# Moving layer-norm statistics on VectorE and pairing products with V in a fused transformer kernel

## The edit

On VectorE, the sum of squares of the second tile and the second row maximum are issued ahead of the layer-norm statistics; before, the statistics came first, then the row maximum, and the sum of squares was the last work of the pass. On TensorE, the products with V for the first token half (t = 0) are written in pairs, rows 64 to 127 and rows 0 to 63 of the output one after the other for each head, as for t = 1; the products for rows 0 to 63, which contracted over 64 partitions in a loop of their own, now contract over all 128.

```diff
@@ attend
                     for h in range(half, HEADS, 2):
                         cols = slice(DH * h, DH * h + DH)
-                        last = nc.tensor.matmul(bank_o[64:P, cols], probsT[:, SLOT[h], 64:P],
-                                                (V1 if t else V0)[:, cols], start=True, stop=True)
-                        if t == 1:
-                            last = nc.tensor.matmul(bank_o[0:64, cols], probsT[:, SLOT[h], 0:64], Vmix[:, cols],
-                                                    start=True, stop=True)
-                if t == 0:
-                    for h in range(HEADS):
-                        cols = slice(DH * h, DH * h + DH)
-                        last = nc.tensor.matmul(bank_o[0:64, cols], probsT[0:64, SLOT[h], 0:64], V0[0:64, cols],
-                                                start=True, stop=True)
+                        nc.tensor.matmul(bank_o[64:P, cols], probsT[:, SLOT[h], 64:P],
+                                         (V1 if t else V0)[:, cols], start=True, stop=True)
+
+                        last = nc.tensor.matmul(bank_o[0:64, cols], probsT[:, SLOT[h], 0:64],
+                                                (Vmix if t else V0)[:, cols], start=True, stop=True)
                 last.then_inc(s_o_ps[t], 1)
@@ VectorE, body
                 if norm:
                     norm_statistics(b)
+                if exists(u):
+                    sum_squares(u, 1)
+                if exists(p):
+                    row_max(p, 1)
                 if exists(o) and not ending(u):
                     statistics(o)
                 if exists(p):
-                    row_max(p, 1)
                     normalize_o(p, 0)
@@ VectorE, body
                 if exists(p):
                     add_attention(p, 0)
-                if exists(u):
-                    sum_squares(u, 1)
                 if norm:
                     norm_output(b)
```

## What the kernel has to compute

```python
q = l2norm(q) * qs; k = l2norm(k) * ksc
q, k = rotary_xpos(q, k)
o = local_attention(q, k, v)      # softmax(8 q k^T, masked) v, by windows
x = x + o @ wo
h = shift_token(x)                # second half of the features comes from the token before
mu = h.mean(-1, keepdims=True); var = h.var(-1, keepdims=True)
h = (h - mu) / jnp.sqrt(var + 1e-05) * lg + lb
h = h @ w1 + b1
a, g = jnp.split(h, 2, axis=-1)
x = x + (a * gelu(g)) @ w2 + b2
```

## The kernel as it stood

| | |
|---|---|
| median of three executions | 475.76 us |
| profiled execution: time, span | 478.31 us, 476.5 us |
| TensorE busy, share of span | 400.5 us, 84% |
| VectorE busy, share of span | 400.1 us, 84% |
| ScalarE busy, share of span | 312.7 us, 66% |
| GpSimd busy, share of span | 252.4 us, 53% |
| sum of squares (`ss`), one | 1212 ns |
| row maximum (`smax`), one | 1213 ns |
| products with V, pair half / last 16 of the first token half, one each | 225 ns, overlapping |

### Profiler output for the unedited kernel

How to read it: one execution, slowest core, us unless ns; L and a number is a source line. 1 busy time by engine, 2 the same in 40 slices (tenths; PEclk the granted TensorE clock), 3 DMA queues, 4 the chain that set the end, 5 groups by cost and what they waited for, 6 DMA issues and landing times. The chain is left out here.

```text
span 476.5 us, 12971 instructions
## 1 busy us (share of the span) xinstructions
PE 400.5 (84%) x4296; PEld 331.1 (69%) x4296; DVE 400.1 (84%) x959; ACT 312.7 (66%) x871; POOL 252.4 (53%) x194
## 2 busy tenths in 40 slices
PE   1556866697989999999999999998989898998854
PEld 0445653476777878787878878786878787877744
DVE  1899937889898988989898989897999999996654
ACT  1443233466768878787787978796777777877521
POOL 0350107858464748474748475657484848573110
PEclk9966557799999999999999999999999999999887
DMA  8720022001041101011120111310202020101000
GB/s 184 243 70 1 16 52 77 1 35 48 27 103 40 49 34 50 33 50 47 36 71 29 60 38 44 103 45 30 66 27 66 27 66 27 57 29 57 7 17 23
DMA packets 28088, 24.82 MB, mean 52 GB/s; under 512 B 9589, under 2 KB 21023, under 8 KB 28063
## 3 DMA queue, kind: packets, MB, share of 16 engines
q1 hardware_dynamic: 28063, 24.50, 17.7%
HBM read 5.97 MB, written 1.05 MB: 15 GB/s over the span
## 5 line engine op out<-in xcount | busy, mean ns | idle before, releaser
L912 ACT ACTIVATE probs<-banks,nbias,sc 128x128 f32<-128x128 f32 x256 | 113.9, 463 | 72.3 <-DVE nbias L1214 72.3
L484 POOL TENSOR_TENSOR rnorm<-ssf,minus_half 128x16 f32<-128x16 f32 x32 | 93.4, 2920 | 108.3 <-DVE ssf L1198 108.3
L476 POOL TENSOR_TENSOR qrot<-rot_c,rot_s 128x512 f32<-128x512 f32 x32 | 40.7, 1272 | 36.0 <-DVE rot_s L1182 36.0
L912 ACT ACTIVATION_READ_ACCUMULATOR probs<-banks,nbias,sc 128x1 f32 x256 | 53.7, 210 | 0.0
L625 PE MATMUL banks<-wqkv_hi,hT_hi 128*128 128x512 f32 (+1 forms) x96 | 44.0, 458 | 6.5 <-ACT squares L904 4.1
L1179 DVE TENSOR_TENSOR rot_c<-banks,rot_tab 128x512 f32<-128x512 f32 x64 | 43.8, 684 | 1.8 <-PE banks L625 1.7
L1182 DVE TENSOR_TENSOR rot_s<-banks,rot_tab 128x512 f32<-128x512 f32 x64 | 43.5, 680 | 0.0
L706 PE MATMUL banks<-ident,probs 128*128 128x128 f32 x256 | 37.8, 281 | 5.2 <-ACT probs L912 4.2
L1191 DVE TENSOR_REDUCE ss<-squares 128x16 f32<-128x1024 f32 x32 | 38.8, 1212 | 2.7 <-ACT squares L904 2.3
L476 POOL TENSOR_TENSOR krot<-rot_c,rot_s 128x512 f32<-128x512 f32 x32 | 40.7, 1273 | 0.0
L904 ACT ACTIVATE squares<-banks 128x512 f32<-128x512 f32 x64 | 38.0, 602 | 3.5 <-DVE rot_s L1182 3.5
(11 more groups left out here) (118 smaller groups left out, 1075.1 us busy)
## 6 DMA issues: line engine op xcount, KB each, us to landing
V<-V_next SPq DMA_DIRECT2D x32, 256.0 KB, 2.3
xs<-X SPq DMA_DIRECT2D x16, 128.0 KB, 2.1
Vmix<-V_next SPq DMA_DIRECT2D x16, 128.0 KB, 2.4
Vmix<-V SPq DMA_DIRECT2D x16, 128.0 KB, 2.4
wqkv_sb<-in_L_ffn_wqkv_dram SPq DMA_DIRECT2D x2, 768.0 KB, 8.2
a_xv<-in_L_attn_x_dram SPq DMA_DIRECT2D x4, 256.0 KB, 7.2
X<-a_xn SPq DMA_DIRECT2D x8, 128.0 KB, 2.6
out_dram<-wqkv_sb SPq DMA_DIRECT2D x8, 128.0 KB, 1.8
```

The lines of the kernel that those rows point to most:

```text
L476: nc.gpsimd.tensor_tensor((qrot, krot)[which][t][:, :], rot_c[t][:, which, :], rot_s[t][:, which, :], ALU.add).then_inc((s_qrot, s_krot)[w ...
L484: nc.gpsimd.tensor_tensor(rnorm[t][:, :], ssf[:, :], minus_half[:, :], ALU.pow).then_inc(s_rnorm[t], 1)
L912: last = nc.scalar.activation(probs[t][:, h, :], bank_s[:, half, P * (h % 4):P * (h % 4) + P], ACT.Exp, bias=nbias[t][:, h:h + 1], scale=s ...
```

## Timing with the edit

Run time went up by 9.2%.

The kernel after takes 519.68 us (median of four executions, 519.12 to 521.3) against 475.76 us: a ratio of 1.0919, interval 1.0883 to 1.0955. It is 44 us slower.

The account below looks back on a forecast made before the run. The prediction took the layer-norm chain ending on VectorE, which TensorE waits for, to bound each step of about 22.7 us. About 1.0 us more in each of 14 steps adds 14 us, giving 489 us, range 474 to 500.

Parts of the forecast that it names:

- the chain: Statistics, GpSimd's reciprocal deviation, h2n, transposes, first feed-forward products, awaited by TensorE; h2n to end at 218.35 instead of 216.98.
- about 1.0 reaches TensorE, which had some slack there: Of the 1.4 us on VectorE, about 1.0 a step delays TensorE; 14 steps make 14 us.
- the hold of the floor: On VectorE, the floor of the squares may be held by up to 0.6 us, behind the query addition.
- the paired products ... just ahead of a wait for VectorE, which grows by as much: On TensorE, the pairs take away about 1 us a step, but the wait for VectorE behind them grows equally.

## Review

### Why the prediction was right in its direction and far too small

**The main cause.** VectorE's new order puts the statistics of the layer norm, and so the reciprocal deviation that GpSimd computes from them, later. GpSimd's next work in its queue is two additions, that of the rotated key and that of the residual with the bias. The normalization h2n on VectorE, which waits for the deviation, now runs against both additions and takes 1.97 us instead of 0.59. In a step of the trace TensorE waits 1.42 us for it, just behind another pause of 1.98, and its granted clock falls to 0.50 for nearly 7 us (229.3 to 236.1). With VectorE's new order alone the kernel took 512.96 us; when GpSimd's additions were also moved behind a power that doesn't hold h2n up, it took 478.4 us, with h2n at 0.60 and the clock at 1.00. A step went from 25.62 us to 23.06, against 22.73 in the kernel before. So the meeting of h2n with those additions, with the fall of the clock that follows from it, is nearly the whole loss of VectorE's part, which is most of the loss. The rest comes with the pairs: they lengthen the other pause of TensorE, and alone they took 489.58 us.

**Right: the chain.** The prediction said that the sum of squares would fill VectorE's idle time, that the bias of the softmax would no longer be held by GpSimd (0.88 to 0.17 us), that h2n could start no earlier, that it would be held by the key addition and the residual, at a cost of 1.37 us, and that the floor of the squares (`ssf`, a small VectorE operation) might be held by up to 0.6. Measured: 1.38 for h2n and 0.53 for the floor; h2n ends 8.28 us after the start of ScalarE's squares in one step of the trace, instead of 6.34. The 1.4 us that leave the end of VectorE's pass bring nothing: VectorE waits there instead, 1.05 us in the same step, for ScalarE's gelu, which waits for TensorE.

**Wrong: "about 1.0 reaches TensorE, which had some slack there".** The prediction let 1.0 of the 1.4 us by which h2n is held count, and put the hold of the floor at nothing in its sum. The two holds add up to 1.91 us. With TensorE kept busy by useless transposes, so that the clock stays at 1.00, the step is still 1.70 us longer than before (24.43 against 22.73). Most of the hold reaches the end; there was little slack.

**Wrong, and the larger error: the clock was left out.** The sum priced a wait of TensorE as the time of the wait. The run with the useless transposes shows what that lacks: with the clock held at 1.00 the whole change took 495.59 us instead of 519.68, and a step 24.43 us instead of 26.16. That is 1.73 us a step, as much again as the hold. Over the fifteen steps from the first h2n to the last, the traces show 337.44 us before, 353.67 with the clock held, and 376.85 with the whole change: 16.2 us by the chain and 23.2 by the clock, together 39.4 of the 40.8 us by which the two spans differ. The prediction had 14 us in all. That is near the chain's part, but partly by luck: in four late steps of the kernel before h2n was held too (1.44 us), so that those steps lost less by the chain.

**Wrong: "the paired products ... just ahead of a wait for VectorE, which grows by as much"**, taken as costing nothing. The wait did grow by as much, from 0.61 to 1.74 us with the pairs alone. But that kernel took 489.58 us: behind the longer pause the clock falls to 0.50 for some 3.4 us of most steps, and the step grows from 22.73 to 23.98 us. In one step of it the clock stayed at 1.00, and that step took 22.72: there the pairs cost nothing and bring nothing, and what they cost in the other steps comes by the clock.

**What stays open.** The two parts don't add: 2.5% and 7.4% alone, 9.2% together, perhaps because one fall of the clock can serve both pauses: either part alone has 3.4 us at 0.50 in most steps, the whole change 6.8 in two steps of three and 3.4 in the third. VectorE's new order keeps a small loss with h2n set free, 0.46% in all and 0.33 us in a steady step, part of which the late steps give back, where h2n is now free too. The trace of that kernel shows the floor taking 0.69 us, held by the query addition, and a wait of 0.59 us for ScalarE's squares, but neither was taken out by itself. With both GpSimd's order changed and TensorE filled, the whole change took 492.38 us at full clock, where 468 to 480 were expected; by its trace the filling delayed the transposes of h2n, and the later work met GpSimd anew, so it can't tell whether anything else is in the change.

### What to carry to other kernels

Filling idle time on one engine shifts what it sends to others: look at what those have queued behind the shifted message, and whether it meets, on VectorE and GpSimd, the very operation that waits for the answer. Before making TensorE faster just ahead of a pause, look at the granted clock behind it: a shorter burst and a longer pause can cost more than they save. Useless products in the pause can be worth their time, if they are sized for the pause that is there and don't run on into the next real work.

### What the runs showed of the hardware that was not expected

GpSimd's power doesn't hold VectorE as its additions do. With the whole change and GpSimd's new order, the power started at 223.16 and lasted 2.90 us; h2n started at 223.22 and took 0.60, where beside the additions it took 1.97. The Trainium skill, SBUF — State Buffer, section "Who interferes with whom", says that a VectorE instruction with two inputs in SBUF contends with a GpSimd instruction that reads SBUF. The Trainium skill says in the same section that a VectorE instruction in a mode that uses both ports, which it lists for copies, casts and tensor_scalar, contends with GpSimd, and that whichever comes first shuts the other out for the whole instruction. The bias, h2n and the floor beside the additions agree (0.88, 1.97 and 0.70 us against 0.17, 0.59 and 0.17); the power, which reads SBUF too, differs, and the measurement decides: its span isn't one whole hold.

How little it takes for the clock to fall was not expected either. One pause of 1.74 us, with 0.35 us of waiting a little later, brought it to 0.50 in most steps of the kernel with the pairs alone, while one step of that kernel with pauses of 1.58 and 0.35 kept 1.00; pauses of 0.61 and 0.35 in the kernel before, and of 0.90 and 0.25 in the one without pairs and with GpSimd's order changed, left it at 1.00.
